# Chosen attention: f32r products of high and low parts for keys and values, first rows scaled one tile later, V's first half copied inside a normalisation

## The chip, the cores and the metric

One core of one Trainium2 chip. The metric is device time in microseconds (us) of one execution; 839.64 us is the median of three runs of the kernel before. TensorE is written PE (its weight loads PEld), VectorE DVE, ScalarE ACT, GpSimd POOL, and SyncE, which issues most DMAs, SP.

## The reference

A gated cross attention, then a gated layer with two attentions, over `x` of 4 batch rows by 1024 tokens by 256 channels. The part at issue is the second, "heavy" attention of the second layer: per batch row, 128 query tokens and 256 key tokens are chosen by a router, gathered, normalised, and put through 8 heads of 64 with one null key and value.

```python
def heavy_attn(xq, ctx, scores_kv, gamma, Wq, Wkv, Wout, null_kv):
    xq, ctx = _rms(xq, gamma), _rms(ctx, gamma)
    q = (xq @ Wq.T).reshape(b, -1, H, DH).transpose(0, 2, 1, 3)
    kv = (ctx @ Wkv.T).reshape(b, -1, H, 2 * DH).transpose(0, 2, 1, 3)
    k, v = kv[..., :DH], kv[..., DH:]
    ...                                  # scores_kv, null key and value ahead of k and v
    attn = softmax(einsum('bhid,bhjd->bhij', q, k) * SCALE)
    o = einsum('bhij,bhjd->bhid', attn, v)
    return o.transpose(0, 2, 1, 3).reshape(b, -1, H * DH) @ Wout.T
x1 = x + tanh(g_xattn) * cross_attention(layernorm(x), ctx_768)
out = x1 + tanh(g_ffn) * (light(layernorm(x1)) + scatter(heavy))
```

## The kernel before

The program has three stages, each an object with one instruction stream per engine: `cross_attention`, then `windowed_attention` (the light attention in windows of 64 tokens, with the router's iterations woven in), then `chosen_attention` (the heavy one). The order of work on each engine is written out by hand; engines meet only at semaphores (`wait_ge`, `then_inc`), and each engine works off its own queue in order.

`windowed_attention` runs four batch rows: `batch_row(b, stage)` with stages descend, descend, bisect and name. In the last row (`name`, `last=True`) the chosen tokens are named and gathered into `X` by POOL. A batch row projects Q, K and V in 24 groups (`project`, line 1339: six f32r products of 512 columns, from high and low parts of x and of the weights), and then steps through `t` in 0 to TB + 2 with TB = 8 tiles: scores of tile t, transposes and values of tile t - 2, projection and store of tile t - 3. ACT copies PSUM tiles and makes exponentials (`weigh`), DVE takes maxima, edges' probabilities (`pTe`, line 1225) and outputs (line 1221), POOL scales probabilities and makes output tiles (line 904). SP loads the chosen attention's weights as soon as the last projection is done (lines 849 to 852).

`chosen_attention` then goes over four rows, called 0 to 3 here. For each, PE turns the 3 x 128 gathered rows (`turn`, line 1565: query rows and two blocks of key rows, two halves of C into banks 4 and 5), DVE scales them by gamma out of PSUM (`scale_turned`, line 1551, tile `xT`), PE makes queries (line 1724), keys (line 1729) and values (line 1740), ACT copies queries and keys (lines 1600, 1604), DVE copies the two halves of V (`values`, line 1654), PE makes scores (line 1756), DVE maxima (line 1659), ACT exponentials (line 1615), DVE sums, reciprocals and scaled probabilities (`normalise`, lines 1673 to 1681), PE transposes (lines 1768, 1775) and the products with V (lines 1808, 1812), and projects (line 1821). DVE adds the result to gathered rows (line 1711), and POOL scatters them. Rows 0 and 1 are projected ahead of the loop; rows 2 and 3 inside it, behind the projection of the row two before. Row 0 is turned and scaled inside the last window tiles.

In this stage all operands are f32; the trace shows each f32 product as two load and product records. Keys are, in the kernel before:

```python
for m in range(HP):
    for c in range(CC):
        ins = pe.matmul(ps[4 + m // 2][:, NKV * (m % 2):NKV * (m % 2 + 1)], Wkv[:, c, P * m:P * (m + 1)],
                        xT[:, c, P:3 * P], start=(c == 0), stop=(c == CC - 1))
```

In the cross attention and the window stage most large products are f32r already: ACT copies a tile into an f32r tile (the high part), DVE or POOL subtracts that from the source (the low part), and PE adds high x high, high x low and low x high. Lines 126, 131, 379, 471, 709 and 1339 are of that kind.

Of the kernel before, what the change touches and what calls it, by code (L numbers as in the profile page):

```python
# [729 lines left out]
def windowed_attention(nc, k, ps, d, li, chosen, sems):  # L730
# [15 lines left out]
    with ExitStack() as stack:  # L746
# [54 lines left out]
        pv_done, oT_made = s.sem("w_pv"), s.sem("w_oT")  # L801
        projected, z_made, out_made = s.sem("w_projected"), s.sem("z_made"), s.sem("out_made")
        k["scale_step"], k["zeroed"], k["null_loaded"], k["hw_loaded"] = scale_step, zeroed, null_loaded, hw_loaded
        k["z_made"], k["z_stored"], k["out_stored"] = z_made, z_stored, out_stored
# [55 lines left out]
        def gpsimd(pool):  # L860
# [18 lines left out]
            def tiles(b, stage):  # L879
                for t in range(TB + 3):  # L880
# [9 lines left out]
                    if stage == "name" and t < G // 2:  # L890
                        if t == 0:
                            for q in range(4):
                                pool.wait_ge(k["cross_stored"][q], 32 * (NT // 4 + 1))
                        pool.wait_ge(idx_made, 1 if t < B // 2 else 2)
                        if t >= 2:
                            pool.wait_ge(x_gathered[t % 2], 32 * (t // 2))
                        for g in PAIRS[t]:
                            gather(g, t)
                    v = t - 3
                    if v >= 0:  # L900
# [11 lines left out]
        def scalar(act):  # L912
# [10 lines left out]
            def batch_row(b, stage, first=False, last=False):  # L923
# [37 lines left out]
                for t in range(TB + 2):  # L961
# [11 lines left out]
                    if t < TB:  # L973
                        weigh(t, 1)
                    if t < 2:
                        for n in fills(t)[HP:]:
                            out_of(n)
# [22 lines left out]
        def vector(dve):  # L1000
# [142 lines left out]
            def batch_row(b, stage, first=False, last=False):  # L1143
# [42 lines left out]
                for t in range(TB + 3):  # L1186
# [83 lines left out]
                    if stage == "name" and t == TB:  # L1270
# [231 lines left out]
def chosen_attention(nc, k, ps, d, sems):  # L1502

    ident, tg, IDX, X, mv, scl = k["ident"], k["tg"], k["IDX"], k["X"], k["xmv"], k["scl"]
    Wq, Wkv, Wo = k["hWq"], k["hWkv"], k["hWo"]
    with ExitStack() as stack:
        s = Space(nc, stack, "chosen", sems)
        s.sb("weights", [P, 3 * CC * IN + HP * C])
# [14 lines left out]
        def p_bank(g):  # L1523
# [3 lines left out]
        z_gathered, scattered = s.sem("z_gathered"), s.sem("scattered")  # L1527
        centred, xn_first, xn_made, x_turned, xT_made = (s.sem(n) for n in (
            "centred", "xn_first", "xn_made", "x_turned", "xT_made"))
        q_mult, k_mult, v_mult = s.sem("q_mult"), s.sem("k_mult"), s.sem("v_mult")  # L1530
# [65 lines left out]
        def scalar(act):  # L1596
# [34 lines left out]

            queries_keys(0)
            queries(1)
            weigh(0)
            keys(1, 1)
            for b in range(B):
# [7 lines left out]
                else:  # L1644
                    weigh(b + 1)
                if b + 2 < B:
                    queries_keys(b + 2)

        def vector(dve):

            def values(n):
                for j in range(2):
                    dve.wait_ge(v_mult, 2 * n + j + 1)
                    dve.tensor_copy(V[:, n % 2, j], v_banks[j]).then_inc(v_made, 1)
# [11 lines left out]

            def normalise(b):
                for half in range(2):
                    at = slice(4 * half, 4 * half + 4)
# [47 lines left out]
        def tensor(pe):  # L1717
            NK, NV = k["NK"], k["NV"]

            def queries_keys(n):  # L1720
                pe.wait_ge(xT_made, 2 * n + 2)
                for m in range(HP):
                    for c in range(CC):
                        ins = pe.matmul(ps[6][:, P * m:P * (m + 1)], Wq[:, c, P * m:P * (m + 1)], xT[:, c, 0:P],
                                        start=(c == 0), stop=(c == CC - 1))
                ins.then_inc(q_mult, 1)
                for m in range(HP):
                    for c in range(CC):
                        ins = pe.matmul(ps[4 + m // 2][:, NKV * (m % 2):NKV * (m % 2 + 1)], Wkv[:, c, P * m:P * (m + 1)],
                                        xT[:, c, P:3 * P], start=(c == 0), stop=(c == CC - 1))  # L1730
                    if m % 2:
                        ins.then_inc(k_mult, 1)

            def values(n):
                pe.wait_ge(kt_made, 2 * n + 1)
                for j in range(2):
                    if j == 1:
                        pe.wait_ge(q_made, n + 1)
                    for c in range(CC):
                        ins = pe.matmul(v_banks[j], xT[:, c, P * (j + 1):P * (j + 2)], Wkv[:, c, IN:2 * IN],  # L1740
                                        start=(c == 0), stop=(c == CC - 1))
                    ins.then_inc(v_mult, 1)
# [33 lines left out]

            pe.wait_ge(k["hw_loaded"], 16 * 3)
            queries_keys(0)
            values(0)
# [46 lines left out]

        return {"engines": (gpsimd, scalar, vector, tensor), "first_rows": first_rows, "scale_turned": scale_turned, "turn": turn}


def build_program(nc, d):  # L1830
    with ExitStack() as stack:
# [8 lines left out]
        with ExitStack() as sems:  # L1840
# [7 lines left out]
            with ExitStack() as early:  # L1848

                w = Space(nc, early, "chosen")  # L1850
                k["hWq"], k["hWkv"], k["hWo"] = w.sb("Wq", [P, CC, IN]), w.sb("Wkv", [P, CC, 2 * IN]), w.sb("Wo", [P, HP, C])
            chosen = chosen_attention(nc, k, ps, d, sems)
            local = windowed_attention(nc, k, ps, d, li, chosen, sems)
# [84 lines left out]
```

## Time and profile before

| | |
|---|---|
| median of three runs | 839.64 us (838.67 to 841.42) |
| the profiled execution | 838.45 us |
| its span, first to last instruction | 836.6 us |
| granted TensorE clock, mean | 0.998 of full speed |
| busy share of the span | PE 97%, PEld 84%, DVE 62%, ACT 62%, POOL 31% |
| instructions | 19957 |

The profile shows one execution. Products on PE overlap, so their records are longer than their spacing; the chain of work that ended last gives the time that a stretch of products really took. Busy shares are means over stages with different limits.

### The profile page before, as it was taken

The page shows a single profiled execution, that of the slowest core. Times are in us where ns is not written, and L with a number is a line of the kernel's source. Part 1 is how long each engine was busy: PE and PEld are TensorE (multiplying, and loading weights), DVE is VectorE, ACT ScalarE, POOL GpSimd, SP SyncE. Part 2 cuts the span into 40 slices and gives each one's busy share as a digit, 9 for nine tenths or more (in the row PEclk, how much of TensorE's full clock was granted, in tenths as well). Part 3 has the DMA queues.
Part 4 walks back from the last instruction along what each step waited for, and adds up shares of the span by engine and source line. Part 5 has one row for each costly group of instructions (what it writes and reads, how often), then busy time and mean ns, then how long its engine had stood idle before and what let it go on. Part 6 is the DMA issues. An engine that isn't in the chain of part 4 may idle for free.

```text
span 836.6 us, 19957 instructions
## 1 busy us (share of the span) xinstructions
PE 812.5 (97%) x7374; PEld 705.4 (84%) x7374; DVE 520.7 (62%) x1509; ACT 517.6 (62%) x2088; POOL 258.4 (31%) x225
## 2 busy tenths in 40 slices
PE   7999989999999999999999999999999999999996
PEld 4799979998999899878888888888888777887774
DVE  3379976766767687853755346555576765754554
ACT  2687759766985898366665567645765456633332
POOL 1142413421422345103441033501353035735000
PEclk9999999999999999999999999999999999999999
DMA  9710000110000010200011000110011003211000
GB/s 276 242 53 32 33 27 13 38 38 14 25 32 32 14 36 29 76 1 2 24 37 45 1 2 32 36 38 1 8 34 40 26 14 134 77 52 33 7 8 13
DMA packets 32887, 35.01 MB, mean 42 GB/s; under 512 B 4256, under 2 KB 31008, under 8 KB 32800
## 3 DMA queue, kind: packets, MB, share of 16 engines
q1 hardware_dynamic: 30416, 30.46, 10.9%
q0 software_dynamic: 960, 2.62, 1.0%
q8 instruction: 49, 0.80, 0.4%
q10 hardware_dynamic: 1424, 0.81, 0.4%
q14 instruction: 38, 0.31, 0.1%
HBM read 16.58 MB, written 13.11 MB: 35 GB/s over the span
## 4 chain that ended last, share of the span: by engine, by line
PE 82%; DVE 9%; ACT 5%; issue 1%; DMA 1%; ACTq 0%; POOL 0%; DVEq 0%
PE psum L1339 16%; PE psum L673 11%; PE psum L709 8%; PE psum L1453 6%; PE psum L714 4%; PE psum L1474 4%; PE psum L1373 4%; PE psum L654 4%; PE psum L1484 3%; PE psum L1430 3%; PE psum L1380 2%; ACT cross_probs L414 2%; PE psum L619 2%; PE psum L689 1%; PE psum L1461 1%; PE psum L1300 1%
## 5 line engine op out<-in xcount | busy, mean ns | idle before, releaser
L414 ACT ACTIVATE cross_probs<-psum,cross_mx 128x77 f32<-128x77 f32 x512 | 160.7, 383 | 36.8 <-DVE cross_mx L492 36.6
L889 POOL TENSOR_TENSOR window_E<-window_E,window_wrc 128x768 f32<-128x768 f32 x64 | 93.6, 1474 | 228.7 <-DVE window_wrc L1250 228.4
L331 POOL TENSOR_TENSOR cross_probs<-cross_probs,cross_rc 128x1232 f32<-128x1232 f32 x32 | 72.1, 2252 | 208.3 <-DVE cross_rc L569 208.3
L414 ACT ACTIVATION_READ_ACCUMULATOR cross_probs<-psum,cross_mx 128x1 f32 x512 | 130.4, 265 | 0.0
L943 ACT ACTIVATE window_E<-psum,window_wmx 128x192 f32<-128x192 f32 x256 | 103.7, 437 | 23.4 <-DVE window_wmx L1199 23.3
L709 PE MATMUL psum<-cross_Uhi,cross_pThi 128*128 128x256 f32 x320 | 80.6, 291 | 0.1
L709 PE MATMUL psum<-cross_Ulo,cross_pThi 128*128 128x256 f32 x320 | 78.0, 283 | 0.0
L1199 DVE TENSOR_REDUCE window_wmx<-psum 128x4 f32<-128x768 f32 x64 | 58.2, 951 | 9.2 <-PE psum L1380 8.5
L1453 PE MATMUL psum<-window_WoT,window_OT 128*128 128x256 f32 x256 | 62.0, 385 | 1.0 <-ACT window_OT L984 1.0
L492 DVE TENSOR_REDUCE cross_mx<-psum 128x6 f32<-128x462 f32 (+1 forms) x96 | 53.0, 574 | 15.6 <-PE psum L673 15.5
L709 PEld LDWEIGHTS psum<-cross_Uhi,cross_pThi 128*128 128x128 f32 x320 | 61.0, 191 | 0.8 <-DVE cross_x1b L552 0.3
L966 ACT ACTIVATE window_wpT<-psum 128x512 f32<-128x512 f32 x64 | 34.6, 593 | 43.6 <-PE psum L1430 43.6
L709 PEld LDWEIGHTS psum<-cross_Ulo,cross_pThi 128*128 128x128 f32 x320 | 61.2, 191 | 0.0
L943 ACT ACTIVATION_READ_ACCUMULATOR window_E<-psum,window_wmx 128x1 f32 x256 | 57.4, 224 | 0.0
L673 PE MATMUL psum<-cross_Ghi,cross_hThi 128*128 128x462 f32 (+1 forms) x192 | 54.7, 366 | 0.4
L406 ACT ACTIVATE cross_pThi<-psum 128x512 fp32r<-128x512 f32 (+1 forms) x96 | 45.2, 582 | 15.5 <-PE psum L654 15.4
L1453 PEld LDWEIGHTS psum<-window_WoT,window_OT 128*128 128x128 f32 x256 | 46.1, 190 | 6.8 <-ACT window_OT L984 1.7
L500 DVE TENSOR_TENSOR cross_pTlo<-psum,cross_pThi 128x512 fp32r<-128x512 f32 (+1 forms) x96 | 51.2, 589 | 0.2 <-ACT cross_pThi L406 0.2
L673 PE MATMUL psum<-cross_Glo,cross_hThi 128*128 128x462 f32 (+1 forms) x192 | 51.3, 348 | 0.0
L673 PE MATMUL psum<-cross_Ghi,cross_hTlo 128*128 128x462 f32 (+1 forms) x192 | 51.1, 347 | 0.0
L714 PE MATMUL psum<-cross_Uhi,cross_pTlo 128*128 128x256 f32 x320 | 43.6, 283 | 0.0
L1474 PE MATMUL psum<-window_wpT,window_V 128*64 128x128 f32 x512 | 42.8, 282 | 0.3 <-DVE window_wpTe L1225 0.3
(252 smaller groups left out, 1942.7 us busy)
## 6 DMA issues: line engine op xcount, KB each, us to landing
all_XR<-x SPq DMA_DIRECT2D x4, 1024.0 KB, 12.1
x_rows<-cross_x1b SPq DMA_DIRECT2D x32, 128.0 KB, 1.7
all_XR<-cross_x1b SPq DMA_DIRECT2D x32, 128.0 KB, 2.0
z_rows<-all_XR SPq DMA_DIRECT2D x32, 128.0 KB, 1.7
out<-window_outb SPq DMA_DIRECT2D x32, 128.0 KB, 1.7
window_Wst<-WqkvT SPq DMA_DIRECT2D x1, 1536.0 KB, 6.3
cross_WqT<-xWqT SPq DMA_DIRECT2D x1, 1024.0 KB, 13.5
cross_Wo<-xWo SPq DMA_DIRECT2D x1, 1024.0 KB, 14.0
```

Source lines behind the costliest of these rows:

```text
L331: pool.tensor_tensor(pr, pr, cols(rc[:, t % 2], M), ALU.mult).then_inc(probs_made, 1)
L414: ins = act.activation(probs[:, t % 4, at], banks_s[j][:, M * hd - c0:M * (hd + 1) - c0], ACT.Exp, bias=mx[:, t % 2, hd:hd + 1], accum_out ...
L492: dve.tensor_reduce(mx[:, t % 2, c0 // M:c1 // M], banks_s[j][:, 0:c1 - c0].rearrange("p (h m) -> p h m", m=M), AX_X, ALU.max, negate=True ...
L673: ins = pe.matmul(banks_s[j][:, 0:c1 - c0], hh[:, t % 2, P * c:P * (c + 1)], g[:, c, c0:c1], start=(n == 0), stop=(n == len(passes) - 1))
L709: pe.matmul(bank_o[:, 0:C], pThi[:, P * q:P * (q + 1)], uu[:, q], start=(q == 0 and uu is Uhi), stop=False)
L714: ins = pe.matmul(bank_o[:, 0:C], pTlo[:, P * q:P * (q + 1)], Uhi[:, q], start=False, stop=(q == KT - 1))
L889: pool.tensor_tensor(e, e, cols(rc[:, t % 2, 4 * g:4 * g + 4], 3 * W), ALU.mult).then_inc(probs_made, 1)
L943: ins = act.activation(E[:, t % 3, h], head_bank(h), ACT.Exp, bias=mx[:, t % 2, h:h + 1], accum_out=sm[:, t % 2, h:h + 1])
L1199: dve.tensor_reduce(mx[:, t % 2].rearrange("p (g i j) -> p g j i", i=2, j=2)[:, g], k["psum"][:, 2 * g:2 * g + 2, 0:6 * W].rearrange("p j ...
L1339: ins = pe.matmul(group_bank(n)[:], lhs, rhs, start=(q == 0), stop=(q == len(passes) - 1))
L1453: ins = pe.matmul(bank_o[:, 0:C], OT[:, P * p:P * (p + 1)], WoT[:, p], start=(p == 0), stop=(p == HP - 1))
L1474: pe.matmul(bank_v[DH * j:DH * (j + 1), P * p:P * (p + 1)], V[:, u, DH * hh:DH * (hh + 1)], pT[:, hh], start=(p == 0), stop=False, skip_gr ...
```

## The change

K and V of the chosen attention are made by three f32r passes (high weights x high x, low weights x high x, high weights x low x) in place of f32 products. For this:
- The high part of `Wkv` is made by ACT in four chunks, the low part by POOL, in tiles TB - 2 (one chunk), TB - 1 (one) and TB (two) of the last window row. The tile of the high part is a new buffer of the window stage.
- The scaled, turned rows are split: DVE scales only the 128 query rows (`xq`), ACT makes the high part of the 256 key rows out of PSUM with gamma as its scale (`high_turned`), DVE the low part (`low_turned`). PE waits for queries at `xq_made`, and for keys at `xlo_made`.
- The scaling of row 0's gathered rows (`first_rows`) moves on DVE from behind the inverse deviations at t = TB to behind the copy of `pTe` at t = TB + 1.
- On DVE, the copy of V's first half of row 1 moves between the two halves of row 0's normalisation.
- The stage's buffers grow, and so lie at other places.

Queries, scores, probabilities and the output projection stay f32.

```diff
@@ windowed_attention
+        hWhi = s.sb("hWhi", [P, CC, 2 * IN], F32R)
+        def chosen_weights(n):
+            at = slice(CC * 2 * IN // 4 * n, CC * 2 * IN // 4 * (n + 1))
+            return flat(k["hWkv"][:])[:, at], flat(hWhi[:])[:, at], flat(k["hWlo"][:])[:, at]
+        def chunks(t):
+            return {TB - 2: (0,), TB - 1: (1,), TB: (2, 3)}.get(t, ())
@@ gpsimd, tiles, behind the gathers of tile t
+                    if stage == "name":
+                        for n in chunks(t):
+                            w, hi, lo = chosen_weights(n)
+                            pool.wait_ge(hWhi_made, n + 1)
+                            pool.tensor_tensor(lo, w, hi.bitcast(F32), ALU.subtract).then_inc(hWlo_made, 1)
@@ scalar, batch_row, behind weigh(t, 1)
+                    if last:
+                        for n in chunks(t):
+                            if n == 0:
+                                act.wait_ge(hw_loaded, 16 * 3)
+                            w, hi, _ = chosen_weights(n)
+                            act.activation(hi, w, ACT.Copy).then_inc(hWhi_made, 1)
@@ scalar, end of batch_row
+                if last:
+                    chosen["high_turned"](act, 0)
@@ vector, batch_row
                     if t == TB + 2 and last:
                         chosen["scale_turned"](dve, 0)
+                        chosen["low_turned"](dve, 0)
...
                         dve.tensor_copy(flat(pTe[:]), ps[4]).then_inc(pTe_made, 1)
+                    if last and t == TB + 1:
+                        chosen["first_rows"](dve)
...
                         rsqrt_newton(dve, k["scl"][:], hA[:], hB[:], scale_step, 2)
-                        chosen["first_rows"](dve)
@@ chosen_attention
-        xn, xT = s.sb("xn", [P, 2, 3, C]), s.sb("xT", [P, CC, 3 * P])
+        xn, xq = s.sb("xn", [P, 2, 3, C]), s.sb("xq", [P, CC, P])
+        xThi, xTlo = s.sb("xThi", [P, CC, 2 * P], F32R), s.sb("xTlo", [P, CC, 2 * P], F32R)
@@ scale_turned
-                dve.tensor_scalar(xT[:, c], ps[4 + c][:, 0:3 * P], gam[:, c:c + 1], None, ALU.mult).then_inc(xT_made, 1)
+                dve.tensor_scalar(xq[:, c], ps[4 + c][:, 0:P], gam[:, c:c + 1], None, ALU.mult).then_inc(xq_made, 1)
+
+        def high_turned(act, n):
+            for c in range(CC):
+                act.wait_ge(xq_made, 2 * n + c + 1)
+                act.activation(xThi[:, c], ps[4 + c][:, P:3 * P], ACT.Copy, scale=k["gam"][:, c:c + 1]).then_inc(xhi_made, 1)
+
+        def low_turned(dve, n):
+            for c in range(CC):
+                dve.wait_ge(xhi_made, 2 * n + c + 1)
+                dve.scalar_tensor_tensor(xTlo[:, c], ps[4 + c][:, P:3 * P], k["gam"][:, c:c + 1], xThi[:, c].bitcast(F32),
+                                         ALU.mult, ALU.subtract).then_inc(xlo_made, 1)
+
+        def passes():
+            Whi, Wlo = k["hWhi"], k["hWlo"]
+            return [(w, xx, c) for w, xx in ((Whi, xThi), (Wlo, xThi), (Whi, xTlo)) for c in range(CC)]
@@ scalar
             queries_keys(0)
+            high_turned(act, 1)
             queries(1)
...
                 if b + 2 < B:
+                    high_turned(act, b + 2)
                     queries_keys(b + 2)
@@ vector
             scale_turned(dve, 1)
+            low_turned(dve, 1)
             maxima(0)
-            normalise(0)
-            values(1)
+            normalise(0, (0,))
+            values(1, (0,))
+            normalise(0, (1,))
+            values(1, (1,))
...
                     scale_turned(dve, b + 2)
+                    low_turned(dve, b + 2)
@@ tensor, queries_keys
+                pe.wait_ge(xlo_made, 2 * n + 2)
                 for m in range(HP):
-                    for c in range(CC):
-                        ins = pe.matmul(..., Wkv[:, c, P * m:P * (m + 1)], xT[:, c, P:3 * P], start=(c == 0), stop=(c == CC - 1))
+                    for q, (w, xx, c) in enumerate(passes()):
+                        ins = pe.matmul(..., w[:, c, P * m:P * (m + 1)], xx[:, c], start=(q == 0), stop=(q == 3 * CC - 1))
@@ tensor, values
-                    for c in range(CC):
-                        ins = pe.matmul(v_banks[j], xT[:, c, P * (j + 1):P * (j + 2)], Wkv[:, c, IN:2 * IN], ...)
+                    for q, (w, xx, c) in enumerate(passes()):
+                        ins = pe.matmul(v_banks[j], xx[:, c, P * j:P * (j + 1)], w[:, c, IN:2 * IN], ...)
@@ tensor
             pe.wait_ge(k["hw_loaded"], 16 * 3)
+            pe.wait_ge(k["hWlo_made"], 4)
```

## Rows read from the trace of the kernel before

**Rows 1.** The page: the chain that ended last, its share by engine.
```profile
PE 82%; DVE 9%; ACT 5%; issue 1%; DMA 1%; ACTq 0%; POOL 0%; DVEq 0%
```

**Rows 2.** The chain in order of time, from 748 us: start, us, work.
```profile
748.35 0.81 PE psum L1565 x6
...
752.83 3.46 PE psum L1729 x16
756.28 3.43 PE psum L1740 x8
...
765.11 0.60 ACT chosen_QT L1600
...
768.11 1.83 ACT chosen_E L1615 x8
...
770.54 1.20 DVE chosen_E L1681 x2
771.75 0.61 DVE chosen_V L1654
...
772.40 0.27 PE psum L1775
...
785.17 3.46 PE psum L1729 x16
...
792.06 0.11 PE psum L1775
```

**Rows 3.** The same chain in the cross attention and the window's projection.
```profile
212.19 2.40 PE psum L709 x20
...
658.79 1.40 PE psum L1339 x6
...
660.30 1.50 PE psum L1339 x6
```

**Rows 4.** Groups by line and shape: busy us, mean ns; idle before.
```profile
L379 ACT ACTIVATE cross_hThi<-psum 128x256 fp32r<-128x256 f32 x32 | 13.6, 424 | 0.0
L471 DVE TENSOR_TENSOR cross_hTlo<-psum,cross_hThi 128x256 fp32r<-128x256 f32 x32 | 13.3, 416 | 7.4 <-ACT cross_hThi L379 7.4
...
L131 POOL TENSOR_TENSOR window_Wlo<-window_Wst,window_Whi 128x384 fp32r<-128x384 f32 x8 | 8.2, 1021 | 1.0 <-ACT window_Whi L126 1.0
...
L916 ACT ACT_TABLE_LOAD x5 | 6.4, 1283 | 0.1
...
L126 ACT ACTIVATE window_Whi<-window_Wst 128x384 fp32r<-128x384 f32 x8 | 5.0, 622 | 0.0
...
L1551 DVE TENSOR_SCALAR chosen_xT<-psum,window_gam 128x384 f32<-128x384 f32 x8 | 4.6, 611 | 1.7 <-PE psum L1565 1.7
```

**Rows 5.** Timeline of VectorE: start us, us, line, work [idle before].
```profile
746.56 0.69 DVE L1225 COPY window_wpTe<-psum 128x512 f32<-128x512 f32 x1
...
762.28 2.36 DVE L1659 TENSOR_REDUCE chosen_mx<-psum 128x4 f32<-128x1024 f32 x2 [0.66 <-PE psum L1756]
...
783.42 0.48 DVE L1711 SCALAR_TENSOR_TENSOR chosen_out_rows<-psum,all_tg,chosen_Z 128x256 f32<-128x256 f32 x1 [1.04 <-PE psum L1821]
```

**Rows 6.** Timeline of ScalarE, same columns.
```profile
737.88 0.60 ACT L984 ACTIVATE window_OT<-psum 128x512 f32<-128x512 f32 x1 [0.61 <-PE psum L1484]
...
743.38 0.60 ACT L984 ACTIVATE window_OT<-psum 128x512 f32<-128x512 f32 x1 [3.85 <-PE psum L1484]
...
781.66 0.24 ACT L1615 ACTIVATION_READ_ACCUMULATOR chosen_E<-psum,chosen_mx 128x1 f32 x1
```

**Rows 7.** SyncE's last weight load: its issue, and size and us to landing.
```profile
695.13 0.47 SPq L852 DMA_DIRECT2D chosen_Wo<-hWoutT  x1
...
chosen_Wo<-hWoutT SPq DMA_DIRECT2D x1, 512.0 KB, 7.4
```

**Rows 8.** Timeline of GpSimd.
```profile
746.74 0.73 POOL L904 TENSOR_TENSOR window_outb<-all_XR,local_null 128x256 f32<-128x256 f32 x1 [4.71 <-DVE all_XR L1221]
...
754.05 1.47 POOL L1579 TENSOR_TENSOR chosen_xn<-chosen_xn,all_scl 128x768 f32<-128x768 f32 x1
```

More of the change, by code:

```diff
@@ L802, in windowed_attention @@
         projected, z_made, out_made = s.sem("w_projected"), s.sem("z_made"), s.sem("out_made")
+        hWhi = s.sb("hWhi", [P, CC, 2 * IN], F32R)
+        hWhi_made, hWlo_made = s.sem("hWhi_made"), s.sem("hWlo_made")
+        k["hWhi"], k["hWhi_made"], k["hWlo_made"] = hWhi, hWhi_made, hWlo_made
+        def chosen_weights(n):
[3 more added lines that the diff above has]
+            return {TB - 2: (0,), TB - 1: (1,), TB: (2, 3)}.get(t, ())
         k["scale_step"], k["zeroed"], k["null_loaded"], k["hw_loaded"] = scale_step, zeroed, null_loaded, hw_loaded
@@ L1504, in chosen_attention @@
     ident, tg, IDX, X, mv, scl = k["ident"], k["tg"], k["IDX"], k["X"], k["xmv"], k["scl"]
-    Wq, Wkv, Wo = k["hWq"], k["hWkv"], k["hWo"]
+    Wq, Wo = k["hWq"], k["hWo"]
     with ExitStack() as stack:
         s = Space(nc, stack, "chosen", sems)
-        s.sb("weights", [P, 3 * CC * IN + HP * C])
+        s.sb("weights", [P, 5 * CC * IN + HP * C])
         Z, out_rows = s.sb("Z", [P, B, C]), s.sb("out_rows", [P, B, C])
-        xn, xT = s.sb("xn", [P, 2, 3, C]), s.sb("xT", [P, CC, 3 * P])
+        xn, xq = s.sb("xn", [P, 2, 3, C]), s.sb("xq", [P, CC, P])
+        xThi, xTlo = s.sb("xThi", [P, CC, 2 * P], F32R), s.sb("xTlo", [P, CC, 2 * P], F32R)
         QT, KT, V = s.sb("QT", [P, HP, P]), s.sb("KT", [P, HP, NKV]), s.sb("V", [P, 2, 2, IN])
@@ L1527, in chosen_attention @@
         z_gathered, scattered = s.sem("z_gathered"), s.sem("scattered")
-        centred, xn_first, xn_made, x_turned, xT_made = (s.sem(n) for n in (
-            "centred", "xn_first", "xn_made", "x_turned", "xT_made"))
+        centred, xn_first, xn_made, x_turned, xq_made = (s.sem(n) for n in (
+            "centred", "xn_first", "xn_made", "x_turned", "xq_made"))
+        xhi_made, xlo_made = s.sem("xhi_made"), s.sem("xlo_made")
         q_mult, k_mult, v_mult = s.sem("q_mult"), s.sem("k_mult"), s.sem("v_mult")
@@ L1646, in scalar, with values @@
                 if b + 2 < B:
+                    high_turned(act, b + 2)
                     queries_keys(b + 2)
         def vector(dve):
-            def values(n):
-                for j in range(2):
+            def values(n, halves=range(2)):
+                for j in halves:
                     dve.wait_ge(v_mult, 2 * n + j + 1)
@@ L1665, in maxima, with normalise @@
                 dve.tensor_tensor(e0[:], null_ps, mx[:], ALU.add).then_inc(shifted, 1)
-            def normalise(b):
-                for half in range(2):
+            def normalise(b, halves=range(2)):
+                for half in halves:
                     at = slice(4 * half, 4 * half + 4)
@@ L1720, in queries_keys @@
             def queries_keys(n):
-                pe.wait_ge(xT_made, 2 * n + 2)
+                pe.wait_ge(xq_made, 2 * n + 2)
                 for m in range(HP):
                     for c in range(CC):
-                        ins = pe.matmul(ps[6][:, P * m:P * (m + 1)], Wq[:, c, P * m:P * (m + 1)], xT[:, c, 0:P],
+                        ins = pe.matmul(ps[6][:, P * m:P * (m + 1)], Wq[:, c, P * m:P * (m + 1)], xq[:, c],
                                         start=(c == 0), stop=(c == CC - 1))
                 ins.then_inc(q_mult, 1)
+                pe.wait_ge(xlo_made, 2 * n + 2)
                 for m in range(HP):
-                    for c in range(CC):
-                        ins = pe.matmul(ps[4 + m // 2][:, NKV * (m % 2):NKV * (m % 2 + 1)], Wkv[:, c, P * m:P * (m + 1)],
-                                        xT[:, c, P:3 * P], start=(c == 0), stop=(c == CC - 1))
+                    for q, (w, xx, c) in enumerate(passes()):
+                        ins = pe.matmul(ps[4 + m // 2][:, NKV * (m % 2):NKV * (m % 2 + 1)], w[:, c, P * m:P * (m + 1)],
+                                        xx[:, c], start=(q == 0), stop=(q == 3 * CC - 1))
                     if m % 2:
@@ L1738, in values @@
                         pe.wait_ge(q_made, n + 1)
-                    for c in range(CC):
-                        ins = pe.matmul(v_banks[j], xT[:, c, P * (j + 1):P * (j + 2)], Wkv[:, c, IN:2 * IN],
-                                        start=(c == 0), stop=(c == CC - 1))
+                    for q, (w, xx, c) in enumerate(passes()):
+                        ins = pe.matmul(v_banks[j], xx[:, c, P * j:P * (j + 1)], w[:, c, IN:2 * IN],
+                                        start=(q == 0), stop=(q == 3 * CC - 1))
                     ins.then_inc(v_mult, 1)
@@ L1825, in tensor @@
                     values(b + 2)
-        return {"engines": (gpsimd, scalar, vector, tensor), "first_rows": first_rows, "scale_turned": scale_turned, "turn": turn}
+        return {"engines": (gpsimd, scalar, vector, tensor), "first_rows": first_rows, "scale_turned": scale_turned, "high_turned": high_turned, "low_turned": low_turned, "turn": turn}
 def build_program(nc, d):
@@ L1851, in build_program @@
                 k["hWq"], k["hWkv"], k["hWo"] = w.sb("Wq", [P, CC, IN]), w.sb("Wkv", [P, CC, 2 * IN]), w.sb("Wo", [P, HP, C])
+                k["hWlo"] = w.sb("Wlo", [P, CC, 2 * IN], F32R)
             chosen = chosen_attention(nc, k, ps, d, sems)
```

## The prediction

> **What bounds the kernel now.** I read the chain of work that ended last first, since busy shares mix four stages. Over the whole span 82% of that chain is TensorE [rows 1]. Then I read the same chain in order of time from the last window tiles on, because everything that the change touches lies there. From the transposes of row 0 of the chosen attention at 748.35 up to 763 us it is TensorE without a hole: query products, 3.46 us of key products, 3.43 us of value products [rows 2]. For rows 2 and 3 it is the same: the key products start at 785.17, values follow, and at 792.06 TensorE goes straight on to the null transpose [rows 2]. In these three rows a microsecond less of K and V products is a microsecond less of time, as long as their operands are there.
>
> Row 1 is different. There the chain leaves TensorE at 765.11 for ScalarE's copy of the queries and its exponentials, and then VectorE: both halves of the normalisation, then the copy of V's first half at 771.75, and only then TensorE's null transpose at 772.40 [rows 2]. So in row 1 faster products pay only together with the moved copy.
>
> **K products.** Before: 4 blocks of 128 columns by 2 halves of C, 8 f32 products, which the trace shows as 16 records in 3.46 us, 0.216 us each for 256 columns [rows 2]. After: 4 blocks by 6 products, 24 f32r products of 256 columns. The cross attention does exactly this shape with f32r operands: 20 in 2.40 us, 0.120 us each, loads included [rows 3]. 24 x 0.120 = 2.88, a gain of 0.58 us per row.
>
> **V products.** Before: 3.43 us [rows 2]. After: 2 halves by 6 products of 512 columns, 12. The window's projection has the same group of six: 1.40 us, or 1.50 where a small product stands before it [rows 3]. 2 x 1.40 = 2.80, a gain of 0.63; with 1.50, 0.43. Per row that is 1.21, and with 0.1 us lost at each of the three groups' switches about 0.9. I take 1.21 and charge the switch between f32 and f32r once per row, 0.05, since the chain shows both 0 and 0.1.
>
> A page weighed against this: the Trainium skill, "FP8 and Floating Point Precision", section TensorE Precision Notes, has true FP32 as four passes through the array. Three products instead of four passes would save a quarter of 6.89, 1.72 us per row (an estimate by that page), where the rows give 1.21. The rows decide: 0.120 us for 256 columns is above half of 0.216.
>
> **Row 1.** On the clock of before: its V products cannot start until ScalarE has copied the first keys out of the bank, at 768.11, where the second half of the exponentials begins [rows 2]. After: V's first half is done at 768.11 + 1.40, with 0.2 that I allow for the pipeline's end at 769.7, VectorE copies it by 770.4 (0.61 us on the chain, 0.7 with its start), and the second normalisation, which could have begun when the exponentials end at 769.94, starts 0.45 late. Its small steps took until 770.54, 0.6 after the exponentials [rows 2], so the null row is ready at 771.0. TensorE finishes V at 768.11 + 2.80 = 770.9. Both say 771.0 instead of 772.40: a gain of 1.4 us, beside the 1.21 that row 0 has given by then. The rest of the normalisation and V's second copy then end about 0.5 us ahead of the next maxima, so nothing is late after it.
>
> **High and low parts of x.** VectorE's scaling of three blocks (0.61 us, twice) becomes one block; ScalarE makes the high part (0.42 us for 256 columns in the nearest row, up to 0.62 by the 384-column row, since a per-partition scale on a copy stands in no row) and VectorE the low part (0.42), each twice [rows 4]. Latency to the last low part: about 0.35 (a third of the columns at a fixed cost, my estimate) + 2 x 0.42 + 0.42 plus waits, some 1.9 us after the transposes, where the scaling alone took 1.14. Keys now wait for it, but the f32 queries go first.
> Row 0: transposes end at 749.16 and keys are due at 752.83 [rows 2], 3.67 later: 1.8 us spare.
> Row 1: low parts end at about 761.0; behind them stand the maxima, due at 762.28 - 1.21 = 761.07 [rows 5]. If these are some tenths late the chain does not see it, as it goes through the queries and ScalarE there [rows 2].
> Rows 2 and 3: ScalarE comes to the high part only after the exponentials of the row before, at 781.90 [rows 6]. High parts by 782.75, low by 783.2. Behind these on VectorE stands the output row at 783.42 [rows 5], and keys are due at 785.17: 0.2 and 2.0 us spare. If ScalarE were 2 us later, keys would stall.
> So I cost this at nothing.
>
> **Weights' high and low parts.** Four copies of 512 columns on ScalarE, 0.65 to 0.83 us each (0.62 for 384, scaled), and four subtractions on GpSimd, 1.0 to 1.4 us each [rows 4], in the last three window tiles. Their source is there: the last of the three loads was issued at 695.13 and took 7.4 us [rows 7], 35 us ahead of ScalarE's copy at 737.88 in tile TB - 1. The first chunk sits ahead of an output copy whose projection comes on TensorE only after the next tile's scores and transposes. The second falls into ScalarE's 0.61 us of idle time before the copy at 737.88 [rows 6]; what does not fit delays that copy, whose projection TensorE takes up at once: 0 to 0.2, I take 0.05. The third and fourth lie in the 3.85 us of idle before 743.38 [rows 6], so they end near 741, and GpSimd's last subtraction by about 744, inside its 4.71 us of idle before 746.74 [rows 8]; the products want it at 752.8. Stores that it pushes back have nobody behind them in that stretch. GpSimd's own rows for row 1 are ready at 755.5 [rows 8], wanted at 758.5.
>
> **First rows.** The three scalings (about 1.06 us) leave a place that is not on the chain, and come behind the copy that ends at 747.25 [rows 5]. They are done at 748.3; TensorE began these transposes at 748.35 by the chain [rows 2]. 0 to 0.15 late, I take 0.1.
>
> **The sum.** Rows 0, 2, 3: 3 x 1.21 = 3.63. Row 1: 1.4. Less 4 x 0.05 for switches, 0.05 for ScalarE's chunk, 0.1 for the first rows: 5.03 - 0.35 = 4.7 us. The profiled execution took 838.45 us (span 836.6 and 1.85 around it), so it would take 833.75. The median shown lies 1.19 above it; on the median 839.64 - 4.7 = 834.9, which I predict. Own range of this case: from 3.1 (0.9 per row and late terms of 0.5) to 5.0 of gain (no late term), 834.6 to 836.5; with the scatter of the three runs of before, 838.67 to 841.42, that is 833 to 837.5.
>
> **Rivals.**
> *An f32r product costs half of an f32 record*: 3.46 / 32 = 0.108 for 256 columns and 3.43 / 16 = 0.214 for 512, so K takes 2.59 and V 2.57, 1.73 less per row, 6.9 in all, 832.7. Against it: 0.120 in a straight run of 20 [rows 3]; for it, that other operands lie elsewhere and may stream better. 0.07. This is what the page's count of passes above would give.
> *The gain is there but a wait eats half of it*: low parts late in rows 2 and 3, or row 1's normalisation pushed back further than 0.45 us by the inserted copy. If row 1 gives only 0.2 and the others 0.9: 2.9 less 0.35, so 837.1. Against it: 2 us spare before the keys. 0.10.
> *ScalarE's scaled copy reloads a table*: a load costs 1.28 us [rows 4]. Before the high part it is covered by the 1.8 to 2.0 us spare; the load back before the next exponentials stands on the chain in rows 1 to 3: 3 x 1.28 = 3.84 given back, 838.8. For it: the profile has table loads where functions change; against: copies and exponentials alternate everywhere without one. 0.05.
> *Weight loads are no longer hidden* (the other side): the change has 36 products a row for 24 pass records, each with a 128-column load. If each load shows with the 0.10 us by which a group is longer behind a small product [rows 3], K takes 24 x 0.22 = 5.3 and V 12 x 0.333 = 4.0, 2.4 more per row, 9.6 in all, 849. It decides from 1.21 / 36 = 34 ns exposed per product. Against it: the 20 products in 2.40 us carry 20 such loads. 0.04.
> The Trainium skill, "TensorE: Matmul & The Clock Gate", section The mechanism (of row and column tiling), says that weight loads overlap running products only in another row group, which speaks for this rival; all rows of K and V fill the array. The trace disagrees with that rule, at 0.120 us a product with its load.
>
> **Chances.** Forecast 0.72, rivals 0.07, 0.10, 0.05 and 0.04, other losses 0.02. The time counts as the same within 0.3%, 2.5 us, about what a measurement of this kernel can tell: 837.1 to 842.2. The forecast and the pass count are faster but for their upper edge, half of the eaten gain and the table reload fall within: faster 0.81, same 0.13, slower 0.06. Leaving 2 in 10 out, with the scatter of the runs, 832.2 to 837.8.
>
> **What would show it.** Key groups of 24 in 2.9 us and value groups of 12 in 2.8 us, with no idle before the first key product in any row; VectorE's V copy of row 1 between two normalisations and the null transpose some 2.6 us earlier than 772.40; no stretch where ScalarE's chunk holds the output copy of tile TB - 3. Wrong, if a key product waits for a low part, if products need over 0.13 us for 256 columns, or if a table load appears beside the high parts.

## The result, and the profile after

The changed kernel takes 834.69 us (median of 5 runs, 834.19 to 838.16) against 839.13 (837.92 to 841.42) for the kernel before beside it: a ratio of 0.9948 [0.9932, 0.9964], 0.52% faster. Forecast were 834.9 us and faster. The profiled execution took 834.69, its span is 832.8.

First the chain in order of time (start, us, work), from the score transposes of tile TB (line 1457) to row 2's null transpose; turns are line 1612 here, keys 1783, values 1794, null transposes 1829:

```profile
738.65 1.02 PE psum L1457 x8
739.68 1.74 PE psum L1480 x8
...
742.60 0.92 DVE window_hA L1299
...
743.54 1.20 DVE window_hA L1301
...
744.76 0.66 DVE all_scl L84
...
747.78 0.61 DVE window_wpTe L1251
...
749.49 0.88 PE psum L1612 x6
...
753.95 2.85 PE psum L1783 x24
756.80 2.80 PE psum L1794 x12
759.59 0.65 PE psum L1612 x6
...
768.04 3.07 PE psum L1794 x12
771.11 0.23 PE psum L1829
...
783.83 2.84 PE psum L1783 x24
786.67 2.80 PE psum L1794 x12
789.47 0.11 PE psum L1829
```

Three things are to be seen. In rows 0 and 2 the keys take 2.84 to 2.85 us and the values 2.80, where [rows 2] have 3.46 and 3.43, and nothing stands between queries, keys and values. In row 1 the exponentials, the normalisation and the copy of V have left the chain after 768.04: the value products lead straight to the null transpose. And ahead of row 0's turn the chain, which before was TensorE all the way from 737.83 to 748.35, goes through VectorE from 741.45 to 748.39. Two marks of the chain of before that [rows 2] do not have, the score transposes of tile TB and the turn of row 1:

```profile
737.83 1.02 PE psum L1430 x8
...
759.72 0.66 PE psum L1565 x6
```

VectorE's timeline of the changed kernel (start, us, line, work, idle before) shows what was slow ahead of the turn:

```profile
742.51 0.99 DVE L1299 TENSOR_SCALAR window_hA<-all_xmv 128x12 f32<-128x12 f32 x1
743.54 1.19 DVE L1301 TENSOR_TENSOR window_hA<-window_hA,all_xmv 128x12 f32<-128x12 f32 x1
744.76 0.65 DVE L84 TENSOR_SCALAR all_scl<-window_hA 128x12 int32<-128x12 int32 x1
745.45 0.17 DVE L87 TENSOR_TENSOR window_hB<-all_scl 128x12 f32<-128x12 f32 x1
...
748.30 1.14 DVE L1570 TENSOR_SCALAR chosen_xn<-all_X,all_xmv,all_scl 128x256 f32<-128x256 f32 x3
...
769.75 0.69 DVE L1703 COPY chosen_V<-psum 128x512 f32<-128x512 f32 x1 [0.51 <-PE psum L1794]
...
780.95 0.88 DVE L1592 SCALAR_TENSOR_TENSOR chosen_xTlo<-psum,window_gam,chosen_xThi 128x256 fp32r<-128x256 f32 x2 [0.44 <-ACT chosen_xThi L1586]
```

The first three work on 12 elements per partition, as the fourth does in 0.17 us. They end at 743.50, 744.73 and 745.41. GpSimd's timeline in the same stretch: its two subtractions of the weights end, at 1.27 us each (the median of the four is 1.274), near 743.5 and at 744.70, and the output tile behind them at 745.39.

```profile
742.21 2.49 POOL L915 TENSOR_TENSOR chosen_Wlo<-chosen_Wkv,window_hWhi 128x512 fp32r<-128x512 f32 x2
744.66 0.73 POOL L921 TENSOR_TENSOR window_outb<-all_XR,local_null 128x256 f32<-128x256 f32 x1
```

In the kernel before the same three steps are short, and GpSimd has only an output tile to make there:

```profile
741.69 0.37 DVE L1271 TENSOR_SCALAR window_hA<-all_xmv 128x12 f32<-128x12 f32 x1
742.09 0.17 DVE L1273 TENSOR_TENSOR window_hA<-window_hA,all_xmv 128x12 f32<-128x12 f32 x1
742.30 0.17 DVE L84 TENSOR_SCALAR all_scl<-window_hA 128x12 int32<-128x12 int32 x1
```

```profile
741.31 0.72 POOL L904 TENSOR_TENSOR window_outb<-all_XR,local_null 128x256 f32<-128x256 f32 x1 [1.24 <-issue]
```

The total time is a poor ruler for tenths. The two tiles ahead of those transposes hold the first two chunks and take 12.91 us in both kernels, yet tile TB is reached 0.82 us later in this execution. That was lost at the start, far from the edit: the chain's group of line 619 begins at 21.75 us instead of 20.80, and in the first 20 us the granted clock was 0.83, against 0.91 in the execution of before. And the six executions of e1 below go from 833.30, at a mean clock of 0.997, to 837.12, at 0.99. So each run is read by stretches of its chain (us; from the start of one group to that of the next, so that "turn to null of row 1" holds the products of rows 0 and 1):

| kernel | transposes of TB to turn of row 0 | turn to null of row 1 | to null of row 2 | to null of row 3 | to the last null | to the end |
|---|---|---|---|---|---|---|
| before | 10.52 | 24.05 | 19.66 | 19.49 | 13.83 | 11.22 |
| after | 10.84 | 21.62 | 18.36 | 18.24 | 13.83 | 11.26 |
| e1_chunks_early | 10.57 | 21.62 | 18.36 | 18.23 | 14.88 | 11.26 |
| e2_first_rows_back | 11.80 | 21.62 | 18.35 | 18.24 | 13.83 | 11.24 |
| e3_order_back | 10.84 | 22.80 | 18.40 | 18.24 | 13.84 | 11.23 |
| e4_values_f32 | 10.85 | 22.88 | 18.88 | 18.88 | 14.94 | 11.21 |
| e5_keys_f32 | 10.83 | 22.32 | 18.97 | 18.86 | 13.84 | 11.30 |
| e6_high_late | 10.86 | 21.61 | 18.36 | 18.24 | 13.83 | 11.29 |
| e7_pool_one_input | 10.57 | 21.61 | 18.36 | 18.24 | 13.84 | 11.21 |
| e8_two_passes | 10.84 | 20.44 | 16.55 | 16.40 | 13.85 | 11.25 |
| e9_two_passes_pool_later | 10.84 | 19.38 | 16.54 | 16.39 | 13.84 | 11.28 |
| e10_early_and_back | 10.52 | 21.64 | 18.34 | 18.24 | 14.87 | 11.27 |

Stretches that an edit does not touch agree within 0.1 us over these runs, but for the last row, told of at the end. From row 0's turn to the end the change takes 88.25 to 83.31, 4.94 us less; ahead of that turn it gives 0.32 back.

### The profile page after: what moved, and what is told of

Its sections match the earlier page's. It is cut to its first block, busy times and chain, and to the rows that moved or that the text cites. A ratio compares the mean times of both kernels' runs of the same rounds, so it can differ in the third digit from the quotient of the medians.

```text
span 832.8 us, 20079 instructions
## 1 busy us (share of the span) xinstructions
PE 807.7 (97%) x7422; PEld 708.0 (85%) x7422; DVE 524.1 (63%) x1517; ACT 522.7 (63%) x2100; POOL 263.3 (32%) x229
## 4 chain that ended last, share of the span: by engine, by line
PE 83%; DVE 10%; ACT 5%; DMA 1%; issue 1%; ACTq 0%; POOL 0%; DVEq 0%
PE psum L1366 16%; PE psum L673 12%; PE psum L709 8%; PE psum L1480 6%; PE psum L714 4%; PE psum L1400 4%; PE psum L654 4%; PE psum L1501 4%; PE psum L1511 3%; PE psum L1457 3%; PE psum L1407 2%; PE psum L619 2%; PE psum L689 1%; PE psum L1794 1%; PE psum L598 1%; PE psum L1327 1%
```

## The experiments

Theory: the gain comes from the cheaper f32r products alone in rows 0, 2 and 3, and from them together with the moved copy in row 1; GpSimd's subtractions hold VectorE up ahead of row 0, which is what is given back. The rivals stand with each run.

**e1_chunks_early.** The chunks of the weights' parts two tiles earlier, none in tile TB.

```diff
-            return {TB - 2: (0,), TB - 1: (1,), TB: (2, 3)}.get(t, ())
+            return {TB - 4: (0,), TB - 3: (1,), TB - 2: (2,), TB - 1: (3,)}.get(t, ())
```

> The weights' four chunks one per tile, in tiles TB - 4 to TB - 1, none in tile TB. Theory (GpSimd's subtractions hold up VectorE's 12-element steps before the inverse square root, 2.83 us for the first three instead of about 0.5): these three take 0.17 to 0.37 us each again, VectorE is about 2 us earlier at the output of tile TB - 2, and the stretch from the transposes that start tile TB to the turn of row 0 falls from 10.84 us to about 10.5: 0.3 us less in all. Rival (the copies on ScalarE or the larger buffers cost the 0.3): the steps stay long or the stretch stays at 10.8. Second rival: the chunks in tiles TB - 4 and TB - 3 hold up the gathers or the probabilities there, and the time rises by up to 1.3 us per tile.

835.87 us, ratio to the kernel before 0.9945 [0.9925, 0.9966]: by the total the same as the change. By the stretch it gains: 10.57 us ahead of the turn instead of 10.84, all of it TensorE on the chain, and VectorE's steps are short, the first held only until GpSimd is done with its output tiles, at 743.95:

```profile
743.54 0.44 DVE L1299 TENSOR_SCALAR window_hA<-all_xmv 128x12 f32<-128x12 f32 x1
744.01 0.17 DVE L1301 TENSOR_TENSOR window_hA<-window_hA,all_xmv 128x12 f32<-128x12 f32 x1
744.22 0.17 DVE L84 TENSOR_SCALAR all_scl<-window_hA 128x12 int32<-128x12 int32 x1
```

So 0.27 of the 0.32 us is the subtractions' place. The four tiles that now hold the chunks take 7.42, 7.42, 7.43 and 5.48 us, within 0.01 of the kernel before, so the second rival falls. That ScalarE's copies moved along is settled by e7, which leaves them where the change has them. Up to the last row this version is 0.27 us shorter than the change, but by its total it is not measurably better.

**e2_first_rows_back.** The scaling of the first rows put back behind the inverse square root.

```diff
-                    if last and t == TB + 1:
-                        chosen["first_rows"](dve)
...
                         rsqrt_newton(dve, k["scl"][:], hA[:], hB[:], scale_step, 2)
+                        chosen["first_rows"](dve)
```

> The three scalings of the first rows go back behind the inverse square root, all else as in the changed kernel. Theory (VectorE sets the pace there because the subtractions hold it up): the scalings' 1.06 us come onto the chain ahead of the output of tile TB - 2, and row 0 is turned 0.9 to 1.1 us later: 1 us slower. Rival (VectorE has room there, as in the kernel before, where the same place cost nothing): no change, or up to 0.15 us faster.

836.23 us, 0.9957 [0.9942, 0.9972]. The stretch grows by 0.96 to 11.80, and the three scalings (1.06 us) now stand on the chain, between the late inverse square root and the output that TensorE waits for:

```profile
749.77 1.06 DVE chosen_xn L1569 x3
750.83 0.39 DVE all_XR L1247
751.23 0.61 DVE window_wpTe L1251
...
752.92 0.81 PE psum L1611 x6
```

With the subtractions where the change puts them, the move is worth 0.96 us. Whether it is worth anything without them is e10's question.

**e3_order_back.** VectorE's order of row 1 as before.

```diff
-            normalise(0, (0,))
-            values(1, (0,))
-            normalise(0, (1,))
-            values(1, (1,))
+            normalise(0)
+            values(1)
```

> Both halves of row 0's normalisation again before both copies of V of row 1, products as in the changed kernel. Theory (row 1 needs the moved copy): the null transpose of row 1 comes 1.0 to 1.2 us later, 1 us slower; the f32r products alone give row 1 next to nothing. Rival (the products give row 1 its gain): no change within 0.2 us.

836.95 us, 0.9967 [0.995, 0.9984]. Row 1's stretch rises by 1.18 to 22.80, and its chain ends as in [rows 2], in the second normalisation and then the copy of V. Against before that is 1.25 less, which is row 0's gain alone (1.27). So the products alone give row 1 nothing, and the moved copy opens all of its 1.16 us.

**e4_values_f32** and **e5_keys_f32.** Values alone, then keys alone, by f32 products of the weights and x's high part; x's low part is left out of V or of K.

```diff
-                    for q, (w, xx, c) in enumerate(passes()):
-                        ins = pe.matmul(v_banks[j], xx[:, c, P * j:P * (j + 1)], w[:, c, IN:2 * IN],
+                    for c in range(CC):
+                        ins = pe.matmul(v_banks[j], xThi[:, c, P * j:P * (j + 1)].bitcast(F32), k["hWkv"][:, c, IN:2 * IN],
```

> Values as f32 products of the high part of x alone with the f32 weights, so x's low part is left out of V; keys stay f32r. Theory (products lie on the chain in rows 0, 2 and 3, and end together with the normalisation in row 1): value groups take 3.43 instead of 2.80 us, 0.63 in each of three rows and about 0.5 in row 1: 2.4 us slower. Rival (the gain came from the order and the later scalings): under 1 us slower.

837.11 us, 0.9972 [0.9958, 0.9986]. Rows 0 and 1 together lose 1.26, row 2 0.52, row 3 0.64: 2.42 us. In row 1 the group takes 3.70 instead of 3.43, as the f32r group takes 3.07 instead of 2.80: either form pays 0.27 more where TensorE starts it behind ScalarE's copy of the first keys. Another 1.1 us stands in the last row, where no value product is: the granted clock fell there (below).

> Keys as f32 products of the high part of x alone with the f32 weights, so x's low part is left out of the keys; values stay f32r. Theory: key groups take 3.46 instead of 2.85 us, 0.61 in each of rows 0, 2 and 3; in row 1 the keys lie beside ScalarE's exponentials, so 0: 1.8 us slower. Rival (keys on the chain in all rows): 2.4 us slower.

837.63 us, 0.9969 [0.9955, 0.9984]. By the stretches 0.70, 0.61 and 0.62: 1.93 us. Row 1 has 0.08 of it, but not because its keys stay off the chain. There the longer keys take the place of ScalarE's copy on it, and the values, straight behind them, take 2.79 instead of 3.07:

```profile
766.99 3.46 PE psum L1783 x16
770.44 2.79 PE psum L1794 x12
```

The two add up to 4.35 of the 4.94; of the rest row 1 has 0.45, since there e4 loses 0.63 and e5 0.08 of its 1.16.

**e6_high_late.** Two idle copies of 352 columns on ScalarE ahead of each high part in rows 2 and 3.

```diff
+                for w in range(2 if n >= 2 else 0):
+                    act.activation(k["idle"][:, n - 2, c, w], ps[4 + c][:, 0:352], ACT.Copy)
                 act.activation(xThi[:, c], ps[4 + c][:, P:3 * P], ACT.Copy, scale=k["gam"][:, c:c + 1]).then_inc(xhi_made, 1)
```

> In rows 2 and 3 ScalarE makes two copies of 352 columns that nobody reads ahead of each high part, about 1 us for each half of C, so the last low part comes 2.0 us later. Theory (2.0 us spare ahead of the keys, and the normalisation behind the output row is early): key products start behind the queries with 0 to 0.2 us of idle time, rows 2 and 3 as long as before. Rival (a wait of the keys for low parts is near): up to 2 us of idle time ahead of the keys in each of the two rows.

836.24 us in a single run; rows 2 and 3 are unchanged, 18.36 and 18.24. VectorE's last low part now ends at 784.79, and the keys still start right behind the queries, at 785.39:

```profile
784.31 0.48 DVE L1595 SCALAR_TENSOR_TENSOR chosen_xTlo<-psum,window_gam,chosen_xThi 128x256 fp32r<-128x256 f32 x1 [0.59 <-ACT chosen_xThi L1589]
```

```profile
783.61 1.78 PE psum L1780 x16
785.39 2.85 PE psum L1786 x24
```

So the high and low parts have slack to lose: in the change the low parts end at 781.83 and the keys start at 783.83, the 2.0 us that the prediction gave them. The idle copies were shorter than expected and took 1.4 us of these, not 2.0; 0.6 are left, and how a longer delay would end was not tried.

**e7_pool_one_input.** The last two subtractions on GpSimd replaced by plain copies, with one input; this leaves out the subtraction for half of the weights' low part.

```diff
-                            pool.tensor_tensor(lo, w, hi.bitcast(F32), ALU.subtract).then_inc(hWlo_made, 1)
+                            if n >= 2:
+                                pool.tensor_copy(lo, w).then_inc(hWlo_made, 1)
+                            else:
+                                pool.tensor_tensor(lo, w, hi.bitcast(F32), ALU.subtract).then_inc(hWlo_made, 1)
```

> In tile TB GpSimd copies the weights instead of subtracting (one input in place of two), so half of the weights' low part is not the low part. Theory (GpSimd's work as such holds up VectorE's small steps): they still end when GpSimd's instructions end, 2 us or more for the first three if a copy of 512 columns takes as long as the subtraction, less if it is shorter. Rival (it takes GpSimd's two inputs): the three steps fall to about 0.17 us each while GpSimd copies.

836.74 us in a single run. VectorE's three steps, and GpSimd beside them:

```profile
744.83 0.33 DVE L1302 TENSOR_SCALAR window_hA<-all_xmv 128x12 f32<-128x12 f32 x1
745.19 0.52 DVE L1304 TENSOR_TENSOR window_hA<-window_hA,all_xmv 128x12 f32<-128x12 f32 x1
745.74 0.66 DVE L84 TENSOR_SCALAR all_scl<-window_hA 128x12 int32<-128x12 int32 x1
```

```profile
744.51 1.17 POOL L916 CAST chosen_Wlo<-chosen_Wkv 128x512 fp32r<-128x512 f32 x2
745.64 0.73 POOL L924 TENSOR_TENSOR window_outb<-all_XR,local_null 128x256 f32<-128x256 f32 x1
```

The holding does not need two inputs on GpSimd: steps that take 0.17 us each undisturbed (the second and third of e1) last until the end of one copy and of the next, 0.33 and 0.52. The copies are half as long as the subtractions, so VectorE loses less, TensorE stays on the chain, and the stretch is 10.57, as in e1.

**e8_two_passes.** The pass of the weights' low part with x's high part left out (the mark of a group's last product, not shown, moves with it).

```diff
-            return [(w, xx, c) for w, xx in ((Whi, xThi), (Wlo, xThi), (Whi, xTlo)) for c in range(CC)]
+            return [(w, xx, c) for w, xx in ((Whi, xThi), (Whi, xTlo)) for c in range(CC)]
```

> The pass low weights x high x left out of keys and values. Theory (rows 0, 2 and 3 are set by the products): key groups of 16 in 1.90 us, value groups of 8 in 1.87, 1.88 us less in each of three rows; in row 1 VectorE's normalisation ends at the same place as V, so only about 0.4 less there: 6.0 us less. Rival (products set row 1 too): 0.93 less in row 1. Second rival (operands come too late for shorter groups): idle time ahead of keys or values.

829.67 us in a single run. Groups of keys fall to 1.92 and of values to 1.87, and rows 2 and 3 by 1.81 and 1.84. But rows 0 and 1 give 1.18 us together, half of what was expected (1.88 and 0.4): products are not what bounds row 1 any more. Its chain goes through VectorE's scaling of the exponentials, which takes 2.43 us for two instead of the 1.29 of the change, beside an instruction of GpSimd for row 3 that ends at 767.37:

```profile
766.09 2.43 DVE L1730 TENSOR_TENSOR chosen_E<-chosen_E,chosen_rc 128x512 f32<-128x512 f32 x2
```

```profile
765.90 1.47 POOL L1626 TENSOR_TENSOR chosen_xn<-chosen_xn,all_scl 128x768 f32<-128x768 f32 x1
```

In the change the same instruction ends at 767.55, before the scaling begins at 767.95: it was out of the way by 0.4 us.

**e9_two_passes_pool_later.** e8, and GpSimd's work for row 3 behind row 0's products with V.

```diff
+            pool.wait_ge(pv_done, 1)
             normalise(3)
```

> The kernel of e8_two_passes (the pass of the weights' low part with x's high part left out), with GpSimd's rows of row 3's normalisation made to wait for the end of row 0's value products, so that they no longer run beside VectorE's scaling of the exponentials in row 1. Theory (in e8 GpSimd's two-input instruction at 765.90 to 767.37 held VectorE's two scalings, 2.43 us instead of 1.29, and so kept most of the second pass's gain from row 1): the scalings take 1.29 us together again, and the stretch from the turn of row 0 to the null products of row 1 falls from 20.44 to about 19.3 us; rows 2 and 3 stay at 16.55 and 16.40. Rival (something else bounds row 1, such as the copy of V on ScalarE or the queries): the stretch stays at 20.4, whatever the scalings take.

828.18 us in a single run. The stretch to row 1's null transpose falls by 1.06 to 19.38, rows 2 and 3 stay, and the scaling is back at 1.29:

```profile
765.70 1.29 DVE L1731 TENSOR_TENSOR chosen_E<-chosen_E,chosen_rc 128x512 f32<-128x512 f32 x2
```

The rival falls (the copy of V that it names is VectorE's, not ScalarE's). One wait on an engine off the chain is worth 1.06 us here.

**e10_early_and_back.** e1's place of the chunks and e2's place of the first rows together.

> The changed kernel with the chunks of the weights' high part placed earlier (as in e1_chunks_early, so that no subtraction of GpSimd stands in the stretch) and the scaling of row 0's first rows put back where the kernel before has it, right behind the inverse square root. Theory (the old place cost 0.96 us in e2 only because the subtractions held VectorE's small steps up; without them it costs nothing): the stretch from the transposes of tile TB to the turn of row 0 takes about 10.5 to 10.6 us, as in the kernel before (10.52) and in e1 (10.57). Rival (the old place is dear by itself beside the new order): about 11.5 us, the 0.96 us of e2 on top of e1's 10.57.

836.77 us in a single run; the stretch ahead of the turn is 10.52, that of the kernel before to the hundredth, with TensorE alone on the chain. So the old place of the first rows costs nothing by itself; e2's 0.96 is the price of the two together. The move alone (e1 against e10) costs 0.05, which is within the 0.1 by which untouched stretches differ.

## Why the prediction was right

The sum was right in size. Of its parts the products, the high and low parts and row 1's mechanism were right; one term that was put at nothing, GpSimd's share of the weights, was wrong, and some errors of a few tenths cancel.

**Products.** Keys were put at 2.88 us and measure 2.85, values at 2.80 and measure 2.80. Rows 0, 2 and 3 fall by 1.27 (11.37 to 10.10, turn to turn), 1.30 and 1.25, against 1.21 less 0.05 for switches between f32 and f32r. No switch shows: the four of them were charged 0.2 us, and none of these rows gains less than 1.21. e4 and e5 give the two halves alone. The rivals on both sides fall with this: not 0.108 us for 256 columns but 2.85 / 24 = 0.119, and no weight load shows in it, though one load's record is 0.188 us long. Three passes of f32r cost 5.65 of the 6.89 us of f32, 0.82 of them, and not the three quarters that the prediction weighed by a count of passes.

**Row 1.** 1.16 us instead of 1.4. The step, that the moved copy lets TensorE set the null transpose, held: e3 takes the whole gain back. The size missed 0.24 us, because the value group starts behind a copy and not behind other products (3.07 against 2.80; e4 shows the same with f32, and in e5, behind the keys, it is 2.79). The prediction read both halves of the normalisation on row 1's chain in the kernel before; only the second half is on it, from 769.97. The forecast bound through VectorE was 771.0 on the clock of before, and the copy of V stands between the two normalisations as foreseen. VectorE has the null row ready at 770.92:

```profile
770.75 0.17 DVE L1727 TENSOR_TENSOR chosen_e<-chosen_e,chosen_rc 128x8 f32<-128x8 f32 x1
```

Counted from row 1's turn that is 771.05 on the clock of before, and the null transpose comes at 771.24. So VectorE is only 0.2 us off the chain in row 1; e8 shows what comes of that.

**High and low parts, costed at nothing.** They cost nothing. ScalarE's two high parts take 0.84 us together in row 0, with no table load beside them (there are 11 in the whole span in both kernels), so that rival falls; 2.0 us are spare before the keys in row 2, as worked out, and e6 takes 1.4 of them without a loss. The rival of the wait that eats the gain falls too.

**Weights on ScalarE, 0.05 us.** Nothing: the second chunk ends at 738.61, and the output copy starts at 738.70, right behind TensorE, which came to the end of the products with V that it copies at 738.65.

**Weights on GpSimd, costed at nothing: the step that failed.** That they fit "inside its 4.71 us of idle before 746.74" is true of GpSimd, whose last subtraction ends at 744.70 (743.88 on the clock of before, with 744 forecast). But its idle time was VectorE's free way: the two subtractions, and the output tile that they push back, held three small steps of VectorE, in the kernel before 0.37, 0.17 and 0.17 us, for 2.83 us, and brought VectorE onto the chain. Together with the first rows, put at 0.1, this costs 0.32 us; e1 and e10 part them into 0.27 and 0.05. Signs of it were in the trace of before and were not read. There the first of the three steps lasted 0.37 us, to 742.06, and GpSimd's output tile beside it was done at 742.03. Plainer still are VectorE's copies of line 1141: half of the 56 take 0.29 us or less, and the longest 1.49. Here the second of two waits for the end of GpSimd's second instruction:

```profile
715.71 0.18 DVE L1250 RECIPROCAL window_wrc<-window_wsm 128x4 f32<-128x4 f32 x1 [1.36 <-ACT window_E L943]
715.91 1.76 DVE L1141 COPY window_VS<-window_V 64x256 f32<-64x256 f32 x2
```

```profile
714.49 3.04 POOL L889 TENSOR_TENSOR window_E<-window_E,window_wrc 128x768 f32<-128x768 f32 x2 [1.24 <-DVE window_wrc L1250]
```

The Trainium skill, "SBUF — State Buffer", section Who interferes with whom, has this as an exclusive lock on a port pair that VectorE and GpSimd share, held for the whole instruction, for VectorE operations with two inputs in SBUF or in a two-port mode. The rows agree in what is held (operations from SBUF to SBUF on one or two tiles: the copies here, 0.99, 1.19 and 0.65 us above, 2.43 in e8) and in what is not: two reductions out of PSUM at 762.15 take 2.35 beside GpSimd, and as long at 774.12 with GpSimd idle. Not everything from SBUF to SBUF is held: the reciprocal at 715.71 takes its 0.18 us while GpSimd's first instruction runs.

**First rows.** The move, out of a place "that is not on the chain", was taken as a cost of 0.1 us. Beside the subtractions it is rather what keeps their damage at 0.32: with the scalings in the old place it is 1.28 us (e2). Without the subtractions the old place is as good (e10).

**The sum.** 1.27 + 1.16 + 1.30 + 1.25 = 4.98, 0.04 of it lost after the last null, less 0.32: 4.62 us by the stretches, against 4.7 forecast. That it comes so near is partly luck: row 1 was put 0.24 too high and GpSimd's work 0.27 too low in cost, while the switches, ScalarE's chunk and the first rows were charged 0.3 us more than they cost, and rows 0, 2 and 3 gave 0.19 more than 3 x 1.21. The medians differ by 4.44, and the two profiled executions by 3.76; there the 0.82 us lost ahead of tile TB hides as much of the gain.

## What to carry to other kernels

Idle time of an engine is free only if its work there holds no other engine. Before work goes into GpSimd's idle time, look at what VectorE does from SBUF to SBUF beside it, and whether that is near the chain. Where such a pair met here, moving one of the two was worth 0.27 us (e1) and 1.06 (e9), where a row of faster products gave 1.25 to 1.30. And where the chain leaves an engine in one of several equal rows, as it left TensorE in row 1, making that engine faster gave next to nothing there (e3) until the order on the other engine was changed with it.

## What the runs showed of the hardware

A step on twelve elements per partition cost VectorE 0.17 us, and up to 1.19 us beside GpSimd's subtractions; beside its copies, with one input, up to 0.52 (e7).

In the last row of e1, e4 and e10 the granted clock fell, with no edit there. A window of e1 and then of the changed kernel (the window, its us, the us that PE, PEld, DVE, ACT and POOL were busy with their counts of instructions, the granted clock, and the DMA share and GB/s):

```profile
815.00:820.00 5.00, 4.22 (x23) 3.38 (x20) 3.33 (x10) 2.79 (x13) 0.00 (x0) 0.77 0.00 0
```

```profile
815.00:820.00 5.00, 3.88 (x26) 3.23 (x25) 4.08 (x11) 2.63 (x12) 0.00 (x0) 1.00 0.00 0
```

The mean of 0.77 mixes full speed with the lower level, 1.2 of 2.4 GHz: in windows of 1 us the clock is 1.00 up to 817 us, 0.82 in the next, 0.50 from 818 to 821, and 0.97 in the next. In e1 TensorE stood idle from 816.51 to 817.28 before the output projection, which then took 3.46 us instead of 2.00, and the row 1.05 us more. The changed kernel's TensorE is idle as long at the same place, from 815.76 to 816.53, without a fall. Two of the three kernels have the early chunks, e4 hasn't. Two of e1's executions had a mean clock of 0.997, and four of the 25 executions of the kernel before that ran beside e1 to e4 had 0.990 or 0.991. So I take it for scatter; that is not shown, and whether the early chunks make it more frequent stays open.
